# A separate instruction order for the two filling steps of a pipelined attention layer

### Which function is being tuned?

```
x = x + attention0(layernorm(x))      # 16 heads of 16, rotary positions, causal softmax
x = x + swiglu0(layernorm(x))
x = x + attention1(layernorm(x))      # grouped heads
x = x + experts1(layernorm(x))        # the best 2 of 8 experts per row

def attention0(x):                    # per sequence: x is 256 x 256
    q, k, v = rope(x @ wq), rope(x @ wk), x @ wv
    scores = q @ k.T / 4 + causal_mask
    return softmax(scores) @ v @ wo
```

### Which lines change?

In steps -2 and -1 TensorE and VectorE get lists of their own. TensorE's part: both transpositions of sequence `t + 2`, the value projection of `t + 1`, the transposition and both projections of `t + 3`, and then the six score pairs of `t + 1`, with the transposition of the first half of the maxima behind the fourth. VectorE follows that order, and its layer norm statistics of `t + 4` stand between the two rotations of `t + 3`. The lists of ScalarE, GpSimd and the DMA queues stay as they are. No instruction is added or removed.

```diff
@@ in attention() @@
+            def filling(t):
+
+                return isinstance(t, int) and -2 <= t < 0
+
             def pe_step0(pe, t, p):
...
+                if filling(t):
+                    pe_qkT(pe, t + 2, 0, 5)
+                    if live(t + 1):
+                        pe_proj(pe, t + 1, q, 6, 2 * E, E, S.v_ps)
+                    pe_qkT(pe, t + 2, 1, 7)
+                    pe.wait_ge(S.qkT_lo, (t + 2) * 2 + 1)
+                    pe_xT(pe, t + 3, 5)
+                    pe_proj(pe, t + 3, q, 5, 0, E, S.qk_ps)
+                    pe_proj(pe, t + 3, q, 7, E, E, S.qk_ps)
+                    for k in range(4):
+                        core(k)
+                    if live(t + 1):
+                        pe_mT_half(pe, t + 1, q, 0)
+                    core(4)
+                    core(5)
+                    return
                 if live(t):
                     pe_mT_half(pe, t, p, 1)
                 core(0)
@@ in v_step0() @@
+                if filling(t):
+                    v_qkT(dve, t + 2, 0, 5)
+                    v_qkT(dve, t + 2, 1, 7)
+                    v_xT(dve, t + 3, q, 5)
+                    v_rope(dve, t + 3, 0, 5)
+                    v_ln(dve, t + 4)
+                    v_rope(dve, t + 3, 1, 7)
+                    for k in range(4):
+                        maxima(k)
+                    if live(t + 1):
+                        v_m_half(dve, t + 1, 0)
+                    maxima(4)
+                    maxima(5)
+                    return
                 if live(t):
                     v_m_half(dve, t, 1)
```

### What does the profiler show before the change?

One profiled execution on the slowest core, in us unless ns is written; L12 is line 12 of the kernel. 1 busy time (PEld: TensorE's weight loads), 2 busy tenths in 40 slices (PEclk: granted clock), 3 DMA queues, 4 the chain that ended last, 5 costly groups with the idle time before them and its releaser, 6 DMA issues.

```text
span 1158.9 us, 22961 instructions
## 1 busy us (share of the span) xinstructions
PE 978.4 (84%) x7572; PEld 820.3 (71%) x7572; DVE 676.0 (58%) x1656; ACT 492.4 (42%) x1063; POOL 411.9 (36%) x540
## 2 busy tenths in 40 slices
PE   4799999999998999999999778879696099999910
PEld 3567777777766888888888666656586088988810
DVE  3578887888764454444453356764777245566623
ACT  2165655555556333333332234534341055555510
POOL 5345444454423200000000256532335771044155
PEclk8799999999999999999999867988655599999965
DMA  7766566666640720000000066650101364367534
GB/s 245 175 180 167 161 170 169 173 150 180 170 119 3 291 83 1 1 0 0 0 1 1 11 149 146 146 128 2 33 1 59 119 210 144 120 186 203 159 114 127
DMA packets 110750, 130.30 MB, mean 112 GB/s; under 512 B 12006, under 2 KB 101868, under 8 KB 110572
## 3 DMA queue, kind: packets, MB, share of 16 engines
q1 hardware_dynamic: 93292, 102.22, 32.4%
q0 software_dynamic: 6144, 16.79, 4.8%
q10 hardware_dynamic: 11232, 10.23, 2.6%
HBM read 64.04 MB, written 64.49 MB: 111 GB/s over the span
## 4 chain that ended last, share of the span: by engine, by line
PE 64%; DVE 12%; issue 9%; POOL 5%; ACT 5%; DMA 4%; SPq 1%; POOLq 0%; DVEq 0%; ACTq 0%
PE bank L1561 5%; PE bank L1562 5%; PE bank L1563 5%; PE bank L1989 4%; PE bank L344 3%; PE bank L240 3%; PE bank L291 3%; DVE a_negm L637 3%; PE bank L241 3%; PE bank L242 3%; PE bank L1622 2%; PE bank L1624 2%; PE bank L1625 2%; PE bank L1991 2%; PE bank L1990 2%
## 5 line engine op out<-in xcount | busy, mean ns | idle before, releaser
L637 DVE TENSOR_REDUCE a_negm<-bank 128x2 f32<-128x512 f32 (+1 forms) x192 | 123.1, 682 | 17.9 <-PE bank L291 17.3
L509 ACT ACTIVATE a_prob<-bank 128x512 f32<-128x512 f32 x192 | 104.2, 595 | 63.2 <-PE bank L323 63.1
L2069 POOL DMA_INDIRECT m_yg<-sorted_out,m_rows x64 | 60.8, 950 | 127.7 <-DMA sorted_out<-m_y 91.1
L1561 PE MATMUL bank<-f_xF_hi,wff_hi 128*128 128x512 f32 x256 | 102.7, 401 | 0.9 <-DVE f_hf L1584 0.9
L1563 PE MATMUL bank<-f_xF_hi,wff_lo 128*128 128x512 f32 x256 | 101.4, 396 | 0.0
L1562 PE MATMUL bank<-f_xF_lo,wff_hi 128*128 128x512 f32 x256 | 101.3, 396 | 0.0
L1584 DVE TENSOR_TENSOR f_hf<-bank,f_sg 128x512 f32<-128x512 f32 x64 | 44.2, 691 | 96.4 <-PE bank L1563 76.3
L757 POOL TENSOR_SCALAR_AFFINE_SELECT a_prob<-a_prob 128x1024 f32<-128x1024 f32 x64 | 68.4, 1093 | 42.9 <-ACT a_prob L509 42.5
L1576 ACT CAST f_h_hi<-f_hf 128x512 fp32r<-128x512 f32 x64 | 39.7, 620 | 95.1 <-DVE f_hf L1584 95.1
L2007 DVE TENSOR_TENSOR m_h<-bank,m_sg 128x176 f32<-128x176 f32 (+1 forms) x156 | 35.6, 270 | 75.7 <-ACT m_sg L1998 75.3
L1622 PE MATMUL bank<-wff_hi,f_h_hi 128*128 128x256 f32 x256 | 71.7, 280 | 0.4 <-DVE x_res L1662 0.4
(11 more groups left out here) (247 smaller groups left out, 2953.2 us busy)
## 6 DMA issues: line engine op xcount, KB each, us to landing
scr<-a_split SPq DMA_DIRECT2D x96, 256.0 KB, 2.5
a_Q<-scr SPq DMA_DIRECT2D x64, 192.0 KB, 3.4
a_K<-scr SPq DMA_DIRECT2D x64, 192.0 KB, 4.3
m_xt<-sorted_in SPq DMA_DIRECT2D x78, 128.0 KB, 2.2
sorted_out<-m_y ACTq DMA_DIRECT2D x78, 128.0 KB
sorted_in<-f_zeros SPq DMA_DIRECT2D x12, 768.0 KB, 9.7
pair<-b_split SPq DMA_DIRECT2D x16, 256.0 KB, 3.1
out<-x_res SPq DMA_DIRECT2D x32, 128.0 KB
```

Source lines behind the costliest of these rows:

```text
L509: nc.scalar.activation(o, src, ACT.Exp, scale=float(HD) ** -0.5).then_inc(S.exps, 1)
L637: nc.vector.tensor_reduce(R.negm[:, p, j, heads[0]:heads[0] + n], ps[bank][:, :].rearrange("p (h k) -> p h k", h=n), axis=AX.X, op=ALU.max ...
L1561: pe.matmul(o[:, :], wh, xh, start=(c == 0), stop=False)
```

### How long did it take before?

| | before |
|---|---|
| median of 3 runs | 1158.35 us (1156.88 to 1161.4) |
| profiled execution | 1160.73 us, its span 1158.9 us |
| TensorE (PE) busy | 978.4 us (84%) |
| VectorE (DVE) busy | 676.0 us (58%) |
| ScalarE (ACT) busy | 492.4 us (42%) |
| GpSimd (POOL) busy | 411.9 us (36%) |
| chain that ended last | PE 64%, DVE 12%, issue 9%, POOL 5%, ACT 5%, DMA 4% |

### What happened to the run time?

Run time stayed within half a per cent, up by 0.47%.

| | before | after |
|---|---|---|
| median (22 runs each) | 1160.84 us | 1164.71 us (1161.25 to 1169.32) |
| ratio to before | 1 | 1.0047, 95% interval 1.0032 to 1.0062 |
| profiled execution, its span | 1160.73 us, 1158.9 us | 1161.09 us, 1159.4 us |
| PE, DVE, ACT, POOL busy | 978.4, 676.0, 492.4, 411.9 us | 976.7, 676.0, 492.5, 411.7 us |

The kernel became slower by 0.47% of 1160.84 us, that is 5.5 us (3.7 to 7.2 us); the two medians alone differ by 3.87 us, but the 22 runs of before include two disturbed ones (1275.31 and 3047.7 us), which the ratio leaves out (the means without them are 1159.74 and 1165.22 us). The profiled execution of after took 1161.09 us, less than any of its 22 runs, so the two profiles are compared stage by stage and not by their ends.

The account below looks back on a forecast made before the run. Bound, while the pipeline fills, by a chain from TensorE through ScalarE, VectorE and GpSimd back. Step 0 3.5 us late, perhaps one or two more for the clock, about half given back: 4 us, so 1162.5 us, range 1157 to 1168.

Parts of the forecast that it names:

- The norm on GpSimd: Step -2: the 3.1 us norm precedes the rotation's addition, which slips from 30.23 to about 33.3 us and ends near 34.5.
- Transposes and projections of step -1: Step -1: 10 us as in step -2, to 44.5; VectorE's norm and second rotation take about 2 us, to 46.5.
- Six pairs take 12.3 us: Step -1: each pair takes 2.05 us from mask to last maximum; step 0 starts near 58.9 instead of 55.39 us.
- one or two microseconds for the clock: Score pairs of step -1: a lower granted clock among sparse score matmuls could add one or two us to the 3.5 us delay.
- A smoother step 0: Step 0: running smoother, it could give back about half; the text does not say of what.
- The rest of the delay: Later steps are full of TensorE work, so what remains of the delay stays: 4 us.
- The rival: Filling steps: GpSimd's norm costs nothing, TensorE fills the whole 4.93 us wait for keys, time near 1153.5 us; faster had 0.08.

### Why was the prediction right, and where its steps were off?

The direction and the size were right: 1162.5 us (4 us above the 1158.35 us of the three runs of before) was forecast within 1157 to 1168 us, and the measured median is 1164.71 us with a ratio of 1.0047 (5.5 us, 3.7 to 7.2). The main cause is the new place of VectorE's layer norm statistics, between the two rotations, together with a step -1 that now needs the rotations' sums first (steps -2 and -1 are the two that fill the pipeline). With only these statistics moved back between the splits, and the rest of the new order kept, the kernel took 0.9995 of the time before (0.9976 to 1.0014), and the first layer's attention ended at 376.5 us instead of 383.0 (375.7 before). The low clock among the score pairs was still there in that kernel (0.56, 14.6 us in the pairs), and the idle time gained in front paid for it. With the new order in step -2 alone the ratio was 1.0001 (0.9978 to 1.0023).

The prediction's steps, in short, and what was measured:

1. The norm on GpSimd delays the first rotation's addition to 33.3 us, and it ends near 34.5. Right: it ran from 33.31 to 34.57 us, behind 1.7 us of GpSimd's part of the norm, though its terms were there at 30.33 us.
2. Transposes and projections of step -1 take ten microseconds, to 44.5, and the maxima begin at 46.5. Right: 9.6 us from 34.62 to 44.2 us, and the maxima began at 46.62 us. The ten microseconds came in part by luck. They were those of step -2, without the value projection and with slow projections; in step -1 the way to the projections was longer (6.71 instead of 5.39 us), and the projections were faster (2.87 us at a clock of 1.00, instead of 4.69 us at 0.62).
3. Six pairs take 12.3 us. Mis-sized: they took 14.4 us. The 12.3 us came from one pair of before, between other TensorE work; among pairs alone the granted clock was 0.61 of full speed, which is a mix of the levels 1.2 and 2.4 GHz, and at the lower one the eight score matmuls of a pair took 1.11 instead of 0.66 us. With the clock kept at 1.00 (statistics back, gaps filled by transposes that nobody reads) six pairs did take 12.3 us. The row at 45.00 us, from which 2.05 us per pair were read, is the mask of that pair's second unit; its first mask started at 44.49 us. The sum held even so, because pairs overlap: at 1.00 they followed each other by 2.1 to 2.4 us. The prediction's remark on one or two microseconds for the clock had the missing term, but the sum of 4 us hardly counted it.
4. A smoother step 0 gives back "about half" (of a microsecond or of the clock's loss, the text doesn't say). Wrong in sign: step 0 took 22.04 instead of 20.19 us, because it began at the lower clock (0.87 over the step, 0.97 before). With the gaps between the pairs filled by those transposes, it took 19.92 us, and the attention ended 2.4 us earlier; with the statistics back as well, the clock was 1.00 and step 0 took 18.44 us.
5. The rest of the delay stays to the end. Right for the first layer: 7.58 us late at step 1, 7.3 us at its end. The forecast of 4 us was too small for the first layer by about 3 us (items 3 and 4), and nearer to the whole time. Whether the untouched later stages give anything back isn't shown: they differed by several microseconds from trace to trace. So that the whole time came out so near to the forecast isn't explained by its steps, and may be luck.
6. The rival: without the norm on the chain, TensorE fills the 4.93 us of idle time, and the time ends near 1153.5 us. This way to a gain was mis-priced. With the statistics back, TensorE started step -1's transposes at 31.66 us, 5.0 us earlier than before, and step 0 still began 0.7 us later than before. The idle time was filled, and as much was lost behind it: the pairs had no other work left to stand between them, and 14.6 us passed in them. With the gaps filled as well, and the pairs at the upper clock, step 0 began only 0.2 us earlier than before, and the ratio was 1.0011.

Where the 6.5 us between the changed kernel and the one with its statistics back lie, by the two traces: 2.96 us until the first transposes (GpSimd's norm in front of the addition), 1.28 us from these to the projections (TensorE's granted clock was 0.62 instead of 1.00), 0.9 us until the maxima (the statistics in front of the second rotation), nothing in the pairs, and 1.5 us in step 0 (clock 0.87 instead of 0.90). This split is read from the traces; the experiment shows only the sum. How much of it is GpSimd's order stays open. A run in which only GpSimd's list was changed (its norm behind the first addition) took 1.0037 of the time before (1.0015 to 1.0058), an interval that overlaps that of the changed kernel: the first transposes started at 31.53 us, but the second addition was still behind the norm, TensorE waited 2.50 us for it and then ran its projections at half the clock, 5.29 instead of 2.87 us.

### What carries over to other kernels?

An instruction that is moved on one engine moves its followers on the other engines too: GpSimd's norm waits for VectorE's statistics and stands in GpSimd's list in front of the addition that TensorE needs, so a place on VectorE that looked free held up TensorE by 3 us. Before work is pulled forward into an idle gap, ask what it stood between: the projections had stood in the gaps of the score pairs, and with them gone the gap in front was filled at the price of gaps behind (granted clock of step -1 0.76 before, 0.69 after, and 0.61 in its pairs). And read such a change by the stage's own times: 7 us were plain in the first layer and nearly hidden in the end times of two single traces.

### What did the runs show of the hardware that was not expected?

An advance can be lost to the granted clock. With GpSimd's norm behind the first addition, the two projections of step -1 began 2.59 us earlier than in the changed kernel, but ran at 0.50 for 5.29 us instead of at 1.00 for 2.87 us. What brings the low clock in this stretch isn't settled. Waits of 2.50 and 1.56 us stood in front there; but after waits of 0.72 and 1.56 us (statistics back) the same projections ran at 1.00 for 2.91 us, and after 0.73 and 1.56 us (statistics back and gaps filled, the same TensorE work up to there) at 0.62 for 4.47 us. For that alone one trace of the filling steps can be off by 1.6 us.

And extra work can shorten a stretch: with 38 transposes of the identity among the pairs, and the statistics back, the clock was 1.00 from 43 to 55 us, and step 0 took 18.44 instead of 20.55 us.
